# Reordering the start of an AdaLN feed-forward kernel: earlier weight blocks, and a bias sum on VectorE

**Trace summary.** The page is one execution under the profiler, slowest core; times in us unless marked ns, Lnnn a source line. Parts: engine busy times, 40 slices in busy tenths (PEclk is TensorE's granted clock), DMA queues, the critical chain, the costliest instruction groups (busy, mean ns, idle before and its releaser), DMA issues.

```text
span 151.9 us, 3635 instructions
## 1 busy us (share of the span) xinstructions
PE 147.5 (97%) x1161; PEld 144.9 (95%) x1161; DVE 132.2 (87%) x274; ACT 77.8 (51%) x237; POOL 118.5 (78%) x164
## 2 busy tenths in 40 slices
PE   7999999999999999999999999999999999999992
PEld 6899999899999999999999999999999999999981
DVE  4389979999999997999999999999999999877872
ACT  2567677554546272644446462726444464624441
POOL 7864787989898989898787879797887878796030
PEclk9999999999999999999999999999999999999999
DMA  3999943189999996858393927666343525030306
GB/s 73 272 280 185 192 77 141 52 262 199 240 268 235 304 236 222 214 172 243 108 274 110 254 91 227 192 203 217 138 138 107 173 73 188 19 139 4 138 30 246
DMA packets 27552, 26.34 MB, mean 173 GB/s; under 512 B 2756, under 2 KB 18884, under 8 KB 27534
## 3 DMA queue, kind: packets, MB, share of 16 engines
q1 hardware_dynamic: 26764, 25.87, 63.1%
q0 software_dynamic: 192, 0.11, 0.4%
q10 hardware_dynamic: 578, 0.14, 0.4%
HBM read 17.67 MB, written 8.39 MB: 171 GB/s over the span
## 4 chain that ended last, share of the span: by engine, by line
PE 92%; DVE 4%; issue 1%; ACT 1%; DVEq 0%; ACTq 0%
PE banks L507 59%; PE banks L518 15%; PE banks L575 5%; PE pz L556 2%; PE banks L584 2%; PE pz L564 2%; DVE z L917 2%; PE banks L589 1%; PE pz L565 1%; PE banks L602 1%; DVE u_l L873 1%; PE banks L596 1%; PE banks L549 1%; DVE tail_w L1029 0%; PE pz L610 0%
## 5 line engine op out<-in xcount | busy, mean ns | idle before, releaser
L507 PE MATMUL banks<-WT_h,xT_h 128*128 128x280 f32 (+1 forms) x256 | 75.1, 293 | 0.2 <-DVE u_l L873 0.2
L507 PE MATMUL banks<-WT_l,xT_h 128*128 128x280 f32 (+1 forms) x256 | 73.2, 286 | 0.0
L507 PE MATMUL banks<-WT_h,xT_l 128*128 128x280 f32 (+1 forms) x256 | 73.1, 286 | 0.0
L730 ACT ACTIVATE u_h<-banks 128x280 fp32r<-128x280 f32 (+1 forms) x64 | 25.2, 393 | 47.0 <-PE banks L507 46.7
L507 PEld LDWEIGHTS banks<-WT_h,xT_h 128*128 128x128 f32 x256 | 48.1, 188 | 0.5 <-DVE u_l L873 0.3
L507 PEld LDWEIGHTS banks<-WT_l,xT_h 128*128 128x128 f32 x256 | 48.2, 188 | 0.0
L507 PEld LDWEIGHTS banks<-WT_h,xT_l 128*128 128x128 f32 x256 | 48.1, 188 | 0.0
L339 POOL TENSOR_TENSOR xT_l<-xT,xT_h 128x512 fp32r<-128x512 f32 x29 | 37.7, 1299 | 2.6 <-ACT xT_h L724 0.4
L882 DVE STREAM_TRANSPOSE xT<-x_re 128x512 f32<-128x512 f32 x30 | 33.2, 1106 | 0.3 <-issue 0.3
L873 DVE TENSOR_TENSOR u_l<-banks,u_h 128x280 fp32r<-128x280 f32 (+1 forms) x64 | 27.5, 430 | 5.8 <-ACT u_h L730 5.2
L917 DVE SCALAR_TENSOR_TENSOR z<-small,rinv,eprob 128x128 f32<-128x128 f32 x32 | 25.1, 824 | 1.6
(11 more groups left out here) (131 smaller groups left out, 204.5 us busy)
## 6 DMA issues: line engine op xcount, KB each, us to landing
x_sb<-in_x_dram SPq DMA_DIRECT2D x32, 256.0 KB, 3.5
out_dram<-out_sb SPq DMA_DIRECT2D x31, 256.0 KB, 2.3
x_re<-in_x_dram SPq DMA_DIRECT2D x60, 128.0 KB, 5.2
Wb_sb<-in_L_ffn_W_base_dram SPq DMA_DIRECT2D x4, 256.0 KB, 4.1
W_sb<-in_L_cond_W_dram SPq DMA_DIRECT2D x2, 64.0 KB, 2.5
out_dram<-out_sb ACTq DMA_DIRECT2D x1, 128.0 KB, 1.9
out_dram<-out_sb SPq DMA_DIRECT2D x1, 128.0 KB, 2.0
cond_sb<-in_cond_dram SPq DMA_DIRECT2D x1, 64.0 KB, 2.2
```

The costliest lines, as they stand in the source:

```text
L507: last = pe.matmul(u_ps_of(t, h), a[:, t % TBUFS, c, :], w[:, c, h, 0:COLS[h]], start=(c == 0 and n == 0), stop=(c == DC - 1 and n == 2))
L730: act.activation(u_h[:, t % UBUFS, h, 0:COLS[h]], u_ps_of(t, h), ACT.Copy).then_inc(u_h_ok, 1)
```

**Starting point.**

| | before |
|---|---|
| time, median of 3 (lowest, highest) | 153.89 us (153.65, 157.21) |
| profiled execution, time and span | 153.74 us, 151.9 us |
| PE busy over the span | 147.5 us (97%) |
| DVE busy over the span | 132.2 us (87%) |
| ACT, POOL busy over the span | 77.8 us (51%), 118.5 us (78%) |
| chain that ended last | PE 92%, DVE 4% |
| window 12 to 28 us | PE 15.79 us busy of 16.00, DVE 14.69, ACT 11.77, POOL 12.14 |
| window 28 to 140 us | PE 112.00 us busy of 112.00, DVE 103.43 |
| DMA's mean busy share, 4.5 to 10 us | 0.93 to 1.03 |
| issues of W's blocks 0 and 1 | from 3.01 us on the SyncE queue; first of the four blocks to land took 2.8 us, median 4.1 us |
| granted TensorE clock | 1.00 in every window |

**Task.**

```python
h = gelu(cond @ W0 + b0)            # exact gelu
h = gelu(h @ W1 + b1)
att = softmax(h @ W2 + b2)          # 128 x 8
agg_w = einsum('bk,koi->boi', att, weight[..., 0])
agg_b = att @ bias_k                # 128 x 32: "the rows' bias"
y = einsum('boi,bih->boh', agg_w, x) + agg_b[:, :, None]
result = y @ W_base.T + b_base
ax = y @ A_w.T                      # rank 16
probs = softmax(y @ router_w.T)     # 8 experts
mixed = einsum('bser,bse->bsr', einsum('bsr,erq->bseq', ax, cores), probs)
out = x + result + (mixed @ B_w.T) * 2
```

**Modification.** W's blocks are issued third on SyncE, after `cond` and `W0`. `W1`, `A_w` and `router_w` move to ScalarE's queue, and `W2` and `b2` to GpSimd's. TensorE transposes W's first block between the two layers, in the place of filler transposes, then the second block, the mixing kernels and a new small transpose of the biases, then the first tile of x, and only then A and the router. ScalarE takes the high parts of both blocks, of the first tile and of A ahead of the load of its table for Exp. VectorE no longer copies the first block's high part. The first half of tiles 0 and 1 is multiplied in the order high x high, high x low, low x high (`high_first`). For the rows' bias, two products with their masks and copies go, and VectorE multiplies the attention columns by the biases and sums over the 8 kernels.

```diff
-WARM = {"first": 2, "start": 4, "condT": 3, "h1": 4, "h2": 1}
+WARM = {"first": 2, "start": 4, "condT": 3, "h1": 1}
...
             sp.dma_start(W0_sb[:], W0).then_inc(ld_w0, 16)
-            sp.dma_start(W1_sb[:], W1).then_inc(ld_w1, 16)
-            sp.dma_start(ar_sb[0:R, :], A_w).then_inc(ld_ar, 16)
-            sp.dma_start(ar_sb[R:SM, :], router_w).then_inc(ld_ar, 16)
             load_wb(0)
...
             pool.dma_start(kwn[:], weight.rearrange("(c k) o i one -> (k o) c (i one)", c=KCH)).then_inc(ld_kw, 16)
-            pool.dma_start(kbrep[:], bias_k.unsqueeze(0).to_broadcast([SPT, KC, CH])).then_inc(ld_kb, 16)
+            pool.dma_start(W2_sb[:], W2).then_inc(ld_w2, 16)
+            pool.dma_start(b2_row[:], b2.unsqueeze(0)).then_inc(ld_b2, 16)
+            pool.dma_start(kb4[:], bias_k.unsqueeze(1).to_broadcast([KC, SPT, CH])).then_inc(ld_kb, 16)
...
+            def high_first(t):
+                pe.wait_ge(xT_h_ok, t + 1)
+                if t == 0:
+                    pe.wait_ge(wT_h_ok, OB // 2)
+                    pe.wait_ge(arT_h_ok, 1)
+                for c in range(DC):
+                    pe.matmul(u_ps_of(t, 0), xT_h[:, t, c, :], WT_h[:, c, 0, 0:COLS[0]], start=(c == 0), stop=False)
+                if t == 0:
+                    pe.wait_ge(wT_l_ok, OB // 2)
+                    pe.wait_ge(arT_l_ok, 1)
+                for c in range(DC):
+                    pe.matmul(u_ps_of(t, 0), xT_h[:, t, c, :], WT_l[:, c, 0, 0:COLS[0]], start=False, stop=False)
+                for c in range(DC):
+                    pe.wait_ge(xT_ld_ok, c // (DC // 2) + 1 if t == 0 else t + 2)
+                    last = pe.matmul(u_ps_of(t, 0), xT_l[:, t, c, :], WT_h[:, c, 0, 0:COLS[0]],
+                                     start=False, stop=(c == DC - 1))
+                last.then_inc(u_ps, 1)
...
             keep_busy(WARM["h1"])
+            transposes_w(0)
             pe.wait_ge(ld_w1, 16)
             pe.wait_ge(h1_ok, 1)
             pe.matmul(pz[:, 0:P], W1_sb[:], h1T[:], start=True, stop=True).then_inc(h2_ps, 1)
-            keep_busy(WARM["h2"])
-            transposes_w(0)
+            transposes_w(1)
+            pe.wait_ge(kw4_ok, 1)
+            for c in range(KCH):
+                pe.transpose(kwrep_ps[:, c * P:(c + 1) * P], kw4[:, c].rearrange("p s i -> p (s i)"), ident[:])
+            pe.wait_ge(ld_kb, 16)
+            pe.transpose(kbT_ps, kb4[:].rearrange("p s o -> p (s o)"), ident[0:KC, 0:KC]).then_inc(kwrep_ps_ok, 1)
+            transposes_x(0)
             pe.wait_ge(ld_ar, 32)
...
             transposes_x(1)
-            product(0, 0)
+            high_first(0)
+            pe.wait_ge(kwrep_ok, 1)
+            pe.wait_ge(kbT_ok, 1)
             transposes_w(2)
...
-            product(1, 0)
-            pe.wait_ge(wsum_s_ok, 1)
-            pe.wait_ge(att_s_ok, 1)
-            pe.matmul(attm_ps, att_s[:].rearrange("p s k -> p (s k)"), tmask[:],
-                      start=True, stop=True).then_inc(attm_ps_ok, 1)
+            high_first(1)
             product(0, 1)
-            pe.wait_ge(attm_ok, 1)
-            pe.wait_ge(kbblk_ok, 1)
-            pe.matmul(aggb_col_ps, kbblk[:].rearrange("p s o -> p (s o)"), attm[:],
-                      start=True, stop=True).then_inc(aggb_ps, 1)
             product(1, 1)
             pe.wait_ge(aggb_col_ok, 1)
             pe.transpose(aggb_row_ps, aggb_col[:], ident[:]).then_inc(aggb_row_ps_ok, 1)
...
             act.activation(h1T[:], pz[:, P:2 * P], ACT.Gelu, bias=b0_col[:, 0:1]).then_inc(h1_ok, 1)
+            high_w(0)
...
             act.activation(h2T[:], pz[:, 0:P], ACT.Gelu, bias=b1_col[:, 0:1]).then_inc(h2_ok, 1)
-            act.activation(exp_one[:], one[:], ACT.Exp)
+            high_w(1)
+            high_x(0)
             act.wait_ge(arT_ps, 1)
             act.activation(WT_h[:, :, 0, OH:OH + SM], arT.rearrange("p (c s) -> p c s", c=DC),
                            ACT.Copy).then_inc(arT_h_ok, 1)
-            high_w(1)
-            high_x(0)
+            act.activation(exp_one[:], one[:], ACT.Exp)
...
             low_x(1)
-            dve.scalar_tensor_tensor(out=att_s[:], in0=cexp[:].unsqueeze(1).to_broadcast([P, SPT, KC]),
-                                     scalar=crinv[:, 0:1], in1=sel4[:].unsqueeze(2).to_broadcast([P, SPT, KC]),
-                                     op0=ALU.mult, op1=ALU.mult).then_inc(att_s_ok, 1)
             low_u(0, 0)
...
-            dve.wait_ge(aggb_ps, 1)
-            dve.tensor_copy(aggb_col[:], aggb_col_ps).then_inc(aggb_col_ok, 1)
+            dve.wait_ge(attcol_ok, 1)
+            dve.wait_ge(kbT_ok, 1)
+            dve.tensor_tensor(kbterm[:], attcol[:], kbT[:].unsqueeze(1).to_broadcast([P, TILES, KC]),
+                              ALU.mult).then_inc(kbterm_ok, 1)
+            dve.wait_ge(kbterm_ok, 1)
+            dve.tensor_reduce(aggb_col[:], kbterm[:], AX_X, ALU.add).then_inc(aggb_col_ok, 1)
```

More of the change, by code:

```diff
@@ L94, in adaln_ffn @@
         bmask = sb("bmask", [P, SPT])
-        skmask = sb("skmask", [SK, SPT])
         att_t = sb("att_t", [P, TILES, KC])
-        att_s = sb("att_s", [P, SPT, KC])
         attcol = sb("attcol", [P, TILES, KC])
-        attm = sb("attm", [SK, TILES])
         kwn = sb("kwn", [P, KCH, CH])
@@ L102, in adaln_ffn @@
         kwrep = sb("kwrep", [P, KC, CH])
-        kbrep = sb("kbrep", [SK, CH])
-        kbblk = sb("kbblk", [SK, SPT, CH])
+        kbT = sb("kbT", [P, KC])
+        kb4 = sb("kb4", [KC, SPT, CH])
+        kbterm = sb("kbterm", [P, TILES, KC])
         term = sb("term", [P, 2, KC, CH])
@@ L161, in adaln_ffn @@
         arT = banks[:, R1, 0:DC * SM]
-        kwrep_ps = banks[:, R1, 0:KO]
+        kwrep_ps = banks[:, 2, 0:KO]
         attcol_ps = banks[:, R1, 0:TILES * KC]
@@ L165, in adaln_ffn @@
         wsumT = banks[0:OB, 2, 0:P]
-        attm_ps = pz[0:SK, 0:TILES]
-        aggb_col_ps = pz[:, P:P + TILES]
+        kbT_ps = banks[:, 2, KO:KO + KC]
         aggb_row_ps = pz[0:TILES, 2 * P:3 * P]
@@ L212, in adaln_ffn @@
         rows_back, tail_rows = sem("rows_back"), sem("tail_rows")
-        one_set, ones_set, zeros_set, w0_h_ok = sem("one_set"), sem("ones_set"), sem("zeros_set"), sem("w0_h_ok")
+        one_set, ones_set, zeros_set = sem("one_set"), sem("ones_set"), sem("zeros_set")
         warm_set = sem("warm_set")
         masks_ok, sel4_ok, sel_ok, kw4_ok = sem("masks_ok"), sem("sel4_ok"), sem("sel_ok"), sem("kw4_ok")
-        kwrep_ps_ok, kwrep_ok, kbblk_ok = sem("kwrep_ps_ok"), sem("kwrep_ok"), sem("kbblk_ok")
+        kwrep_ps_ok, kwrep_ok, kbT_ok, kbterm_ok = sem("kwrep_ps_ok"), sem("kwrep_ok"), sem("kbT_ok"), sem("kbterm_ok")
         ident_ok, tail_s_set = sem("ident_ok"), sem("tail_s_set")
@@ L221, in adaln_ffn @@
         clog_ps, cnmax_ok, cexp_ok = sem("clog_ps"), sem("cnmax_ok"), sem("cexp_ok")
-        crinv_ok, att_t_ok, att_s_ok = sem("crinv_ok"), sem("att_t_ok"), sem("att_s_ok")
-        attcol_ps_ok, attcol_ok, attm_ps_ok, attm_ok = (
-            sem("attcol_ps_ok"), sem("attcol_ok"), sem("attm_ps_ok"), sem("attm_ok"))
+        crinv_ok, att_t_ok = sem("crinv_ok"), sem("att_t_ok")
+        attcol_ps_ok, attcol_ok = sem("attcol_ps_ok"), sem("attcol_ok")
         term_ok, half_ok, quarter_ok, mixed_ok = sem("term_ok"), sem("half_ok"), sem("quarter_ok"), sem("mixed_ok")
         ablk_ok, ah_ok, al_ok = sem("ablk_ok"), sem("ah_ok"), sem("al_ok")
-        aggb_ps, aggb_row_ps_ok, aggb_hl_ok, aggb_col_ok = (
-            sem("aggb_ps"), sem("aggb_row_ps_ok"), sem("aggb_hl_ok"), sem("aggb_col_ok"))
+        aggb_row_ps_ok, aggb_hl_ok, aggb_col_ok = (
+            sem("aggb_row_ps_ok"), sem("aggb_hl_ok"), sem("aggb_col_ok"))
         arT_ps, arT_h_ok, arT_l_ok = sem("arT_ps"), sem("arT_h_ok"), sem("arT_l_ok")
@@ L406, in _ @@
             pool.wait_ge(kw4_ok, 1)
[L407 to L411, removed]
             pool.wait_ge(ld_bb, 16)
@@ L486, in product @@
                 elif t == 0:
-                    pe.wait_ge(wT_l_ok, DC // 2 * (h + 1))
-                    if h == 0:
-                        pe.wait_ge(arT_l_ok, 1)
+                    pe.wait_ge(wT_l_ok, OB)
                 elif t == 2:
@@ L503, in product @@
                 for c in range(c0, c1):
-                    if t == 0 and h == 0:
-                        pe.wait_ge(xT_ld_ok, c // (DC // 2) + 1)
                     for n, (a, w) in enumerate(((xT_h, WT_h), (xT_h, WT_l), (xT_l, WT_h))):
@@ L621, in _ @@
             last.then_inc(arT_ps, 1)
-            transposes_w(1)
-            transposes_x(0)
             pe.wait_ge(ld_w2, 16)
@@ L632, in _ @@
                       start=True, stop=True).then_inc(clog_ps, 1)
[L633 to L637, removed]
             transposes_x(1)
-            product(0, 0)
+            high_first(0)
+            pe.wait_ge(kwrep_ok, 1)
+            pe.wait_ge(kbT_ok, 1)
             transposes_w(2)
             pe.wait_ge(sel_ok, 1)
-            pe.wait_ge(kwrep_ok, 1)
             pe.wait_ge(att_t_ok, 1)
@@ L778, in _ @@
```

(21 more changed lines are left out.)

**Estimate beforehand.** TensorE was taken to bound the kernel unless VectorE can't follow: 1.5 to 2 us gained on TensorE alone, mostly given back at the bias, some 0.4 us left; 153.89 - 0.4 = 153.5 us, range 152.3 to 154.5 us.

**Outcome.** Change in run time: +3.1%.

The changed kernel takes 158.25 us (median of 6 runs, 157.82 to 159.99), the kernel before beside it 153.94 us. The ratio is 1.031, with a 95% interval of 1.025 to 1.037: slower, and above the forecast range. The profiled execution took 158.51 us, with a span of 156.7 us against 151.9 us.

What follows compares the result with a forecast made beforehand.

Steps and rivals of the forecast that it cites:

- The first product comes 1.0 to 1.5 us earlier: Start of the kernel: table load out of the way, W's blocks issued about 1.4 us sooner; first product 1.0 to 1.5 us earlier.
- this way to slower: Biases issued fourth on GpSimd's queue land late, hold TensorE ahead of the first tile's transposes; 154.8 us.
- One us of delay: Within the way to slower: the attention's Exp comes a us later than before, and all behind it.
- The chance of 3%: Whole kernel: chance 0.03 of slower by over 2%, beside 0.95 within 2% and 0.02 faster by over 2%.
- The bias sum puts 0.7 to 1.0 us more on VectorE, and TensorE waits for it: Rows' bias: multiplication 0.5 us or more and sum about 0.4 us replace a 0.17 us copy, ahead of TensorE's bias transpose.
- VectorE's waits for TensorE between 16 and 23 us would absorb part of it: Between 16 and 23 us: VectorE's waits for TensorE, about one us in sum, absorb part of the rest.
- the two products' savings: Rows' bias: the two bias products leave TensorE, worth about 0.5 us.
- behind it TensorE is full: From zT's product on: TensorE is full, so the gain of some 0.4 us left there stays to the end.
- a gain of 0.4 us: At zT's product: some 0.4 us left of TensorE's lead after the wait for the bias, taken off 153.89 us.

**Why the prediction was wrong.**

**The main cause.** The kernel became 4.3 us slower (158.25 against 153.94 us) because the reordered loads made the small loads late, and TensorE, which works in order, now stood at one of them, the 4 KB of biases, ahead of the first tile. The biases landed at 9.70 us, and TensorE waited 1.55 us with the first tile's transposes behind. VectorE, which copies the mixing kernels behind that transpose, waited 1.25 us for it. With that one transpose moved behind the tiles' transposes, and VectorE's copy of it with it, the kernel took 155.42 us: 2.8 of the 4.3 us came back. TensorE's wait is 1.55 us of these; the rest no trace shows, as the profiled execution of that kernel was a long one (159.10 us). With all loads back in their old order it took 155.67 us, and the wait was gone.

**"The first product comes 1.0 to 1.5 us earlier": this step failed.** The first tile's product with W was forecast earlier because W's blocks are issued sooner and the table load is out of the way; it came 2.82 us later (12.81 against 9.99 us). W's blocks were indeed issued 1.35 us sooner (1.66 instead of 3.01 us), but the first of them landed after 4.1 us instead of 2.8 us, so that little was won, and the other loads paid: the mixing kernels took 5.4 us to land instead of 3.0 us, from the same issue time. The prediction had left these loads at the durations of a kernel in which they were issued ahead of W's blocks (at 1.69 and 2.56 us, W's from 3.01 us). The same profile had a row of what a small load takes when the large ones have been issued ahead of it, the 8 KB of `cores`, issued at 8.41 us:

```profile
cores_sb<-in_L_ffn_cores_dram POOLq DMA_DIRECT2D x1, 8.0 KB, 6.7
```

With W1, A and the router issued ahead of W's blocks again, and GpSimd's queue left as in the change, the biases landed after 3.1 us, against 6.0 us. So it was not the biases' fourth place in their queue but what had been issued by then: four loads of 256 KB by SyncE in the changed kernel, two in that run. That these, and not W1, A and the router on ScalarE's queue, made the small loads late is likely by their size, but the run moved both. The Trainium skill says in "Trainium Kernel Development and Optimization", section "Key Constraints", that loads issued from SyncE, ScalarE and GpSimd run on the same 16 DMA engines and interleave; the trace agrees, since a reordering of SyncE's and ScalarE's loads delayed GpSimd's first one by 2.4 us.

**The forecast named this way to slower, and priced it at 154.8 us.** That biases which land late hold TensorE ahead of the first tile was right; the size was not, nor that their fourth place was to blame. One us of delay was put down for the attention's Exp; it was 2.66 us (12.94 against 10.28 us). The chance of 3% stood for slower by over 2%, which 154.8 us would not have been.

**The clock was not in the sum at all.** In the profiled execution the granted clock was half (1.2 GHz) from about 12.05 to 15.5 us, after TensorE had worked only 0.45 of the 2 us from 8 to 10, and the first product took 2.83 us instead of 1.62 us: 1.21 us more. From the second tile's transposes to that product it was 0.78 us instead of 0.47 us, which is part of the 2.82 us. With the loads as before the clock stayed full there, and the product took 1.65 us in the same new order. But with filler transposes in the waits TensorE was busy 1.94 of those 2 us, the clock fell all the same, and the kernel took 157.77 us. What makes it fall is open; that the first product of the profiled execution took 1.21 us longer in its low stretch is measured. A full record of the clock went with no shorter time: of the changed kernel's six executions the two with a mean granted clock of 0.998 were the longest (159.69 and 159.99 us), and the four with 0.985 to 0.989, the profiled one among them, took 157.82 to 158.51 us.

**"The bias sum puts 0.7 to 1.0 us more on VectorE, and TensorE waits for it": right.** The multiplication took 0.73 us and the sum 0.42 us, for a copy of 0.17 us: 0.98 us more. TensorE waited 1.16 us at the transpose of the bias. The next step, that VectorE's waits for TensorE between 16 and 23 us would absorb part of it, hardly came about. The profile has three such waits, of 0.37, 0.43 and 0.30 us, and puts them down to ScalarE; after the change two of them, 0.37 and 0.40 us, were still there, and the first stands ahead of the bias sum. With the bias sum alone in the kernel before, the time was 154.69 us, 0.97 us slower, although two products had left TensorE.

**The sum, from the trace.** First product 2.82 us later; half clock in it 1.21 us; from W's third block, which is transposed behind it, to the first product of zT 0.63 us more, with the bias's wait of 1.16 us in it and the two products' savings against it. Together 4.66 us at zT's product, and behind it TensorE is full, as forecast. The forecast was a gain of 0.4 us.

**What stays open.** Without the late loads the rest of the change still cost about 2 us (155.67 us; by the interval 0.4 to 3.4 us), of which the bias sum is about one. A part of the other may be the condition's second layer, whose product waits in TensorE's order behind W's first block and came at 6.49 us instead of 5.39 us. Another may be the late table load: with the loads as before, Exp began 0.39 us after its input was ready, behind that load, and in the kernel before 0.03 us after. Neither was tried by itself.

**What to carry to other kernels.**

Before a large load is moved ahead of small ones, list what each engine waits for first, and take the small loads' landing times from a stretch in which large loads have been issued ahead of them, as they will be then (here 6.7 us), not from the place they leave (2.6 us). A busy share of the DMA engines near 1 is no measure of it: at 0.93 to 1.07 the 4 KB of biases still landed after 3.1 us, with half as many large loads issued ahead. An engine that works in order should not stand at a small, late operand when nothing behind it needs that operand: one transpose, moved some places back, gave 2.8 us here. Moving work from an engine that is full on average to another pays only if the other isn't the one that is waited for at that place: two products of about 0.5 us left TensorE, and it then waited 1.18 us for VectorE.

**What was not expected of the hardware.**

The time from issue to landing of small loads on GpSimd's queue doubled together, whatever their size: 32 KB in 5.4 us, 4 KB in 5.4 and 6.0 us, a few bytes in 5.3 us, against 2.6 to 3.1 us with the small loads ahead. The few bytes waited as long as the 32 KB.

The granted clock fell at about 12.05 us, 2.3 us after TensorE's wait for the biases had ended and with TensorE busy ever since, and it fell as well, at about 11.8 us, where fillers had kept TensorE busy in the waits.

In one execution of the kernel with the biases' transpose moved, which took 159.10 us against a median of 155.42 us, TensorE's work lasted as long as at half clock until about 17 us, under a granted clock recorded as 1.00: four transposes of W took 1.13 us at 5.35 us (0.75 us at 5.80 us in the changed kernel), and the first product's four high matmuls 1.30 us, with no wait of TensorE between 5.4 us and that product. The kernel before looks so in its first us too: four fillers took 1.06 us at 4.54 us, four transposes of the same shape 0.76 us at 6.13 us, and the record is 1.00 for both. There the duration of the matmuls tells more than the record of the clock.
